# Openings of a hybrid attention and expert kernel: operands on VectorE, maxima sent by ScalarE, gate weights first

## Chip, cores and metric

The kernel runs on one core of a Trainium2 chip. The metric is the device time of one execution in microseconds (us). Times and rows are given as "before" where they belong to the kernel ahead of the change.

## What is computed

The input is 16 sequences of 256 tokens with 128 features. Ten sublayers follow each other. Each adds its result to x; the attention sublayers have 16 heads of dimension 8 (L1a: 64):

```
x = x + L0_attn_a(LN(x))                  # hyperbolic attention   (L0a)
x = x + L0_ffn(LN(x))                     # attention with rotation, then experts (F, MOE)
x = x + L0_attn_b(LN(x))                  # plain causal attention (L0b)
x = x + L0_ffn(LN(x))                     # (F, MOE)
x = x + L1_attn_a(LN(x))                  # wide attention (L1a)
x = x + L1_ffn(LN(x))                     # quantised linear layers (Q)
x = x + L1_attn_b(LN(x))                  # causal attention with biases (L1b)
x = x + L1_ffn(LN(x))                     # (Q)
```

The two parts that need telling are the hyperbolic scores and the expert layer:

```
q, k = q/|q| * s, k/|k| * s               # then the exponential map: sinh(nomin) * u / nomin
inner = -q_hyp[0] k_hyp[0] + sum(q_hyp[1:] k_hyp[1:])
scores = (1 - alpha) * (q.k)/sqrt(8) + alpha * (-(arccosh(max(-inner, 1 + 1e-6))**2) / curv)
y = softmax(causal(scores)) * spike_mask @ v

x = rmsnorm(src + attention) ; flat = x.reshape(S, 128)
shared = swiglu(flat @ W_shared_in) @ W_shared_out
g_probs = softmax(flat @ Wg_gate + group_bias)            # 2 groups of 4 experts
e_probs = softmax(logits of the chosen group's experts)   # the two best keep a weight w
out = x + shared + sum_e (swiglu(flat @ W1_shared) @ W2_experts[e]) * w[:, e]
```

## The kernel before

One launch runs all stages. Each is one block, at whose end all engines meet, so a stage begins when the one ahead of it is over, and it has an opening (weights loaded, buffers cleared, statistics of the first sequences, the first sequences worked up one by one) and then a steady part of one period per sequence. In the profile the stages lie at L0a 10.9 to 828.3, F to 1164.4, MOE to 1381.4, L0b to 1695.4, F to 2032, MOE to 2249, L1a to 2948.5, Q to 3041.5, L1b to 3364.8, Q to 3463.6. x stays in SBUF through all of them. VectorE computes means and variances with its statistics instruction, POOL raises the variance to the power −1/2 (L224, `moments_pool`), and normalises (`x_normalise`, L1417/L1419 in L0a, L475/L477 in the narrow stages).

**Stacks.** Scores of heads with dimension 8 would use few rows of PE. So q and k are split into three bf16 parts each (high by ScalarE, the rest by VectorE as a residual and by POOL's `split_parts`), written to `scratch` in DRAM by SP, and read back by SP as stacks, in which the products of the parts lie on different partitions (`qst`, `kst`; SP's `bounce`). Rows of the stacks that no DMA writes must be 0 or 1 and are set by a memset once a stage.

**Hyperbolic stage** (`hyperbolic_attention_stage`, L0a). Per sequence a normalised x is transposed (job "x", PE L1575, ScalarE L1686) and multiplied with all weights (two jobs "f", PE L1577, VectorE L1837). VectorE takes norms (L1879/L1880) and gates (L1867 to L1869), and POOL's `front_operands` computes sinh series, roots and the scaled operands in five pieces, 40 small operations (L1459 to L1522), between which ScalarE takes two roots (`inverse_roots`, L1703/L1705). Two jobs "s" transpose the operands (PE L1584/L1585), ScalarE takes the high part (L1690), VectorE the residual (L1842), POOL splits it (L1424/L1427), SP bounces. PE's inner products (L1614) go to ScalarE's logarithm. Sequences 0 and 1 are worked up before the loop (`jobs.first`): before the change x, f, f of sequence 0, then of "s", then x, f, f of sequence 1; from there `body(b, ...)` runs eight slots u per sequence, a table in `Jobs` says which job stands in which slot, and POOL's `hold(b, u)` opens each. The power for statistics of all later tiles stands on POOL before its first slot. POOL sets four key stacks of 96 x 4096 to zero at the start (L1434) and the values' padding (L1437/L1438); PE starts when all is set.

**Narrow stages** (`attention_stage`, L0b, F, L1b). Every sequence runs through frames; a frame has 8 slots, two sequences are ahead. A frame's scores (PE L630/L637) give row maxima (VectorE L754), which go transposed through PE to ScalarE, which copies them to `mT` (L721, read "m"), and SP sends two DMAs of them into the q stack, `maxima_in(j)`. Then PE makes the scores transposed (L651) with the maximum subtracted, and ScalarE takes exponentials (L688). POOL fills four key stacks with ones before its first split:

```
c(nc.gpsimd.memset(vp[i][:, :, :, 8:9], 1.0))
for i in range(NSTACK):
    nc.gpsimd.memset(kst[i][:, :, :], 1.0).then_inc(zeroed, 1)
```

In F the rotation adds roc and ros (VectorE L772/L774, POOL L484), ScalarE rounds the sum to its high part (L695, `high_part`) and POOL takes the residual (L490).

**Expert stage** (`moe_stage`). SP loads wa, wb, wso, w2, wg, bg, n1, n2 in that order, and all engines wait for the last landing. POOL normalises four sequences (L2023), PE turns them (L2050) into bank M, ScalarE copies (L2110), PE multiplies by the gate weights (L2059) into the same bank, VectorE reads the logits (L2147) and shifts them, ScalarE takes the gate exponentials (L2116/L2118), and then per sequence: up (PE L2067), SiLU (ScalarE L2126), product (VectorE L2281), down (PE L2075/L2081) and combine (VectorE L2218).

## Time and profile before

| | us |
|---|---|
| median of 3 runs | 3465.54 |
| lowest, highest | 3464.23, 3467.48 |
| the profiled execution | 3465.3 |
| its span | 3463.6 |

| engine | busy us | share |
|---|---|---|
| PE | 2719.6 | 79% |
| PEld | 1690.0 | 49% |
| DVE (VectorE) | 2339.5 | 68% |
| ACT (ScalarE) | 1825.5 | 53% |
| POOL (GpSimd) | 1796.9 | 52% |

The span is the time between the first and last recorded instruction, and the profiled execution took 1.7 us more. The mean granted clock of TensorE was 0.893. The shares are means over ten stages; what a changed opening costs is read in the timeline of that opening. A row has its start, its duration, the engine, the line of the kernel, the result and operands, and in brackets the idle time ahead of it with what ended it. SPq is SP's issuing of DMAs; PEld is the loading of PE's weights.

### The profile page before, as it was taken

What the parts mean: (1) busy time and instruction counts of PE and PEld (TensorE: products, weight loads), DVE (VectorE), ACT (ScalarE), POOL (GpSimd) and SP (SyncE); (2) the same over time, 40 slices, a digit from 0 to 9 for tenths busy, and PEclk for the clock granted to TensorE, in tenths of its full rate; (3) what the DMA queues carried; (4) which work ended last, traced back from release to release, by engine and by line L of the source; (5) the groups of instructions that cost most, each with busy time, mean ns of one, the idle gap of its engine ahead of it and who ended that gap; (6) DMA issues with size and microseconds to landing.
All of it is one profiled execution on the core that took longest, in us unless ns stands there. A gap on an engine that the chain in (4) does not pass through costs nothing. (4 is left out here: it accounts for less than half of the span.)

```text
span 3463.6 us, 66790 instructions
## 1 busy us (share of the span) xinstructions
PE 2719.6 (79%) x21298; PEld 1690.0 (49%) x21298; DVE 2339.5 (68%) x5667; ACT 1825.5 (53%) x4163; POOL 1796.9 (52%) x2679
## 2 busy tenths in 40 slices
PE   1666666665788798588678879979999999758877
PEld 0344444443344465244334446557777776624446
DVE  4788888885677488466367748866666665646655
ACT  0788888894466311255346631134445544625546
POOL 5677777776443110555544311055555555855547
PEclk9977877776799899699779989989999999869989
DMA  2222222221333000333133300010000000034310
GB/s 58 54 51 51 53 56 52 52 49 26 74 71 66 23 1 4 74 76 75 26 75 71 67 23 1 1 44 1 0 0 0 0 0 1 15 62 79 76 30 25
DMA packets 136043, 135.16 MB, mean 39 GB/s; under 512 B 25232, under 2 KB 114128, under 8 KB 135504
## 3 DMA queue, kind: packets, MB, share of 16 engines
q1 hardware_dynamic: 135760, 131.65, 17.5%
q8 instruction: 146, 2.39, 0.3%
q14 instruction: 137, 1.12, 0.1%
HBM read 90.14 MB, written 39.85 MB: 38 GB/s over the span
## 5 line engine op out<-in xcount | busy, mean ns | idle before, releaser
L754 DVE TENSOR_REDUCE s_negmax<-s_S 128x4 f32<-128x1024 f32 (+1 forms) x512 | 550.5, 1087 | 287.5 <-PE s_S L637 144.4
L688 ACT ACTIVATE s_probsT<-s_S 128x1024 f32<-128x1024 f32 (+1 forms) x512 | 466.3, 917 | 344.1 <-PE s_S L651 341.4
L957 POOL TENSOR_TENSOR s_probs<-s_probs,s_rinv 128x512 f32<-128x512 f32 (+1 forms) x128 | 188.2, 1471 | 250.1 <-DVE s_rinv L1211 247.5
L1100 ACT ACTIVATE s_probs<-s_S,s_negmax 128x256 f32<-128x256 f32 (+1 forms) x512 | 209.1, 433 | 147.4 <-DVE s_negmax L1201 147.4
L526 POOL TENSOR_SCALAR_AFFINE_SELECT s_probsT<-s_probsT 128x512 f32<-128x512 f32 x256 | 162.0, 637 | 235.9 <-ACT s_probsT L688 233.4
L224 POOL TENSOR_TENSOR rstd<-rstd,neghalf 128x8 f32<-128x8 f32 (+3 forms) x36 | 76.5, 2125 | 393.4 <-DVE rstd L206 343.3
L1750 ACT ACTIVATE s_probs<-s_probs,s_shift,s_SA 128x256 f32<-128x256 f32 (+1 forms) x512 | 236.9, 537 | 0.0
L651 PE MATMUL s_S<-s_qst,s_kst 51*128 51x256 bf16 (+1 forms) x2048 | 189.1, 266 | 58.0 <-DVE s_negmax L754 29.1
L2081 PE MATMUL s_Y<-s_w,s_hid 128*128 128x512 f32 x512 | 230.3, 592 | 0.0
L630 PE MATMUL s_S<-s_kst,s_qst 48*128 48x256 bf16 (+1 forms) x2048 | 196.5, 274 | 28.2 <-DMA s_kst<-scratch 21.4
L1201 DVE TENSOR_REDUCE s_negmax<-s_S 128x4 f32<-128x512 f32 (+1 forms) x128 | 122.4, 956 | 132.7 <-PE s_S L1043 129.6
L1651 PE MATMUL s_O<-s_probsT,s_vp 128*32 128x128 f32 x1536 | 84.2, 330 | 137.9 <-DVE s_probsT L1935 67.3
L569 PE MATMUL s_MA<-s_probsT,s_vp 128*32 128x256 f32 (+1 forms) x3072 | 187.0, 361 | 3.5 <-issue 2.7
L1912 DVE CUSTOM_DVE_ANT_0 s_probs<-s_zz,s_SE 128x256 f32<-128x256 f32 (+1 forms) x512 | 149.9, 346 | 35.2 <-PE s_SE L1617 33.9
L2218 DVE SCALAR_TENSOR_TENSOR s_acc<-s_Y,s_weight,s_acc 128x128 f32<-128x128 f32 x448 | 130.8, 344 | 43.1 <-PE s_Y L2081 39.1
L1895 DVE SCALAR_TENSOR_TENSOR s_zz<-s_zz,s_held 128x512 f32<-128x512 f32 (+1 forms) x128 | 144.8, 1131 | 21.3 <-POOL s_held L1534 17.4
L1605 PE MATMUL s_PT<-ident,s_probs 128*128 128x128 f32 x768 | 148.2, 346 | 1.3 <-ACT s_probs L1750 1.3
L1219 DVE COPY s_probsT<-s_PT 128x512 f32<-128x512 f32 x128 | 87.7, 685 | 89.1 <-PE s_PT L1024 89.1
L651 PEld LDWEIGHTS s_S<-s_qst,s_kst 51*128 51x128 bf16 x2048 | 61.1, 95 | 170.6 <-DVE s_negmax L754 67.2
L1614 PE MATMUL s_SI<-s_kst,s_qst 96*128 96x256 bf16 (+1 forms) x256 | 86.2, 429 | 71.2 <-DMA s_kst<-scratch 70.3
L1534 POOL TENSOR_SCALAR s_held<-s_logs 128x512 f32<-128x512 f32 (+1 forms) x128 | 110.3, 861 | 59.1 <-issue 43.9
L2081 PEld LDWEIGHTS s_Y<-s_w,s_hid 128*128 128x128 f32 x512 | 92.4, 190 | 91.8 <-issue 89.9
(333 smaller groups left out, 7493.6 us busy)
## 6 DMA issues: line engine op xcount, KB each, us to landing
scratch<-s_parts SPq DMA_DIRECT2D x192, 192.0 KB, 2.3
s_kst<-scratch SPq DMA_DIRECT2D x1152, 32.0 KB
s_qst<-scratch SPq DMA_DIRECT2D x768, 32.0 KB
s_qst<-scratch SPq DMA_DIRECT2D x192, 64.0 KB
X<-x SPq DMA_DIRECT2D x4, 512.0 KB, 6.3
s_qst<-s_mT SPq DMA_DIRECT2D x128, 12.0 KB
s_w<-moe_w SPq DMA_DIRECT2D x2, 1024.0 KB, 5.5
out<-X SPq DMA_DIRECT2D x4, 512.0 KB, 5.4
```

Source lines behind the costliest of these rows:

```text
L526: nc.gpsimd.affine_select(out=diag, in_=diag, compare_op=ALU.is_ge, fill=0.0, base=0, pattern=[[0, 2], [0, 2], [1, P]], channel_multiplier ...
L569: ins = nc.tensor.matmul(M[32 * h:32 * h + 32, q0:T], vp[j % 2][:, kt, HC * k + h, :], probsT[:, p % PRING, h % 2, kt * T:(kt + 1) * T - q ...
L630: ins = nc.tensor.matmul(out[:, hh, i * T:i * T + nk], qst[buf][r, 2 * c4 + i, t * P:(t + 1) * P], kst[buf][r, 2 * c4 + i, 0:nk], start=i ...
L651: ins = nc.tensor.matmul(out[:, hh, kt * T:(kt + 1) * T - q0], kst[buf][r, c, kt * P:(kt + 1) * P], qst[buf][r, c, q0:T], start=kt == 0, s ...
L688: nc.scalar.activation(probsT[:, p % PRING, :, 0:n], scores_view("e", p)[:, :, 0:n], ACT.Exp).then_inc(exp_done, 1)
L754: v_.tensor_reduce(out=negmax[:, j % 2, t, :, 2 * c4:2 * c4 + 2], in_=view, axis=AX, op=ALU.max, negate=True).then_inc(max_ready, 1)
L957: nc.gpsimd.tensor_tensor(pr, pr, rinv[:, r, :].unsqueeze(2).broadcast_to([P, HC, nk]), ALU.mult).then_inc(norm_done, 1)
L1100: ins = nc.scalar.activation(probs[:, r, h, 0:keys(u) * P], v[:, h // 2, h % 2, :], ACT.Exp, bias=negmax[:, r, h:h + 1], accum_out=rowsum[ ...
L1605: ins = nc.tensor.transpose(PT[kt][:, h * P:(h + 1) * P], probs[:, v % PRING, h, kt * P:(kt + 1) * P], g.ident[:, :])
L1750: ins = nc.scalar.activation(y, y, ACT.Exp, scale=sa, bias=shift[:, r, h:h + 1])
L1912: ins = v_.tensor_tensor_reduce(out=probs[:, r, h, 0:nk], in0=x[:, part], in1=SE[:, part], scale=1.0, scalar=MASKED, op0=ALU.add, op1=ALU. ...
L2081: ins = nc.tensor.matmul(Y[half][:, :], hid[:, b % 2, HK + kk, t * P:(t + 1) * P], w2[:, kk, half * 4 * P:(half + 1) * 4 * P], start=kk == ...
```

## The change

The change has three parts.

**1. Hyperbolic stage.** `front_operands` takes an engine and its library as arguments and moves out of POOL's program. VectorE calls it for all five pieces of sequence 0 and four of sequence 1; POOL keeps it for the rest. The four key stacks are set to zero by ScalarE, as a copy with scale 0 of a broadcast constant; SP waits for each stack, and PE waits for none. The order of the first jobs becomes x, f, f, s of sequence 0, x, f, f of sequence 1, s of the second half of sequence 0. The normalising of sequence 2 is done between POOL's two splits, and the power of the later statistics stands behind hold(0, 3). The early statistics cover 6 tiles rather than 4.

```
-        early, late = [("x", 0), ("f", 0), ("f", 1)], [("s", 0), ("s", 1)]
+        early = [("x", 0), ("f", 0), ("f", 1)]
+        first_jobs = [(*at, 0) for at in early] + [("s", 0, 0)] + [(*at, 1) for at in early] + [("s", 1, 0)]
...
+                    if j < 2:
+                        sp.wait_ge(stack_zeroed, 2 * j + kind + 1)
...
-                for i in range(2):
-                    for k in range(2):
-                        nc.gpsimd.memset(kst[i][k][:, :, :, :], 0.0).then_inc(zeroed, 1)
...
+                def zero_stack(i, k):
+                    out = kst[i][k][:, :, :, :].rearrange("p e c t -> p (e c t)").rearrange("p (n q) -> p n q", q=P)
+                    nc.scalar.activation(out, g.ident[0:KROWS, :].unsqueeze(1).broadcast_to([KROWS, 4 * T * NPAIR // (2 * P), P]),
+                                         ACT.Copy, scale=0.0).then_inc(stack_zeroed, 1)
+
+                zero_stack(0, 0)
...
                 for n, (kind, k, j) in enumerate(jobs.first):
                     read(kind, k, j, j, n)
...
+                    if (kind, k, j) == ("x", 0, 0):
+                        zero_stack(0, 1)
+                    if (kind, k, j) == ("f", 1, 0):
+                        sigmoid_exp(0, 0)
+                        inverse_roots(0, 0)
+                        zero_stack(1, 0)
+                    if (kind, k, j) == ("f", 1, 1):
+                        inverse_roots(0, 1)
+                    if (kind, k, j) == ("s", 1, 0):
+                        zero_stack(1, 1)
+                        sigmoid_exp(1, 1)
+                        inverse_roots(1, 0)
...
+                    if (kind, k, j) == ("f", 1, 0):
+                        norms(0, 0)
+                        gates(0)
+                        front_operands(dve, v_, 0, 0, 1)
+                    if (kind, k, j) == ("f", 1, 1):
+                        for piece in range(2, 6):
+                            front_operands(dve, v_, 0, 0, piece)
+                    if (kind, k, j) == ("s", 1, 0):
+                        norms(1, 1)
+                        gates(1)
+                        for piece in range(1, 5):
+                            front_operands(dve, v_, 1, 1, piece)
+
+                halves_vector(dve, g, st, g.X, LATER, 6)
```

In POOL's program the start of the stage read before (x_normalise of two sequences, the stacks, the values, the first operands of piece 1):

```order
L1417 TENSOR_TENSOR s_xc<-X,mean 128x256
L1419 TENSOR_TENSOR s_xs<-s_xc,rstd 128x256
L1417 TENSOR_TENSOR s_xc<-X,mean 128x256
L1419 TENSOR_TENSOR s_xs<-s_xc,rstd 128x256
L1434 MEMSET s_kst 96x4096 x4
L1437 MEMSET s_vp 128x1024
L1438 MEMSET s_vp 128x32
L1437 MEMSET s_vp 128x1024
L1438 MEMSET s_vp 128x32
L1468 TENSOR_SCALAR s_alpha<-s_alpha 128x2x16
```

and it now reads (L1532/L1534 normalise, L1549/L1550 set the values, L1539/L1542 split):

```order
L1532 TENSOR_TENSOR s_xc<-X,mean 128x256
L1534 TENSOR_TENSOR s_xs<-s_xc,rstd 128x256
L1532 TENSOR_TENSOR s_xc<-X,mean 128x256
L1534 TENSOR_TENSOR s_xs<-s_xc,rstd 128x256
L1549 MEMSET s_vp 128x1024
L1550 MEMSET s_vp 128x32
L1549 MEMSET s_vp 128x1024
L1550 MEMSET s_vp 128x32
L1539 TENSOR_SCALAR s_parts<-s_resid 128x512
L1542 TENSOR_TENSOR s_parts<-s_resid,s_parts 128x512
L1532 TENSOR_TENSOR s_xc<-X,mean 128x256
```

The stack memsets and the operands are gone, and the first splits follow the values' memsets.

**2. Narrow stages (F, L0b, F, L1b).** VectorE sets the key stacks 0 and 1 behind its first moments, POOL sets stacks 2 and 3 in the second frame. For the first four sequences ScalarE issues the two DMAs of the maxima behind its own copy; SP sends the rest.

```
+        OWN = 4
+
+        def maxima_are_in(eng, j):
+
+            if j < OWN:
+                eng.wait_ge(first_m_in, 32 * (j + 1))
+            else:
+                eng.wait_ge(m_in, 32 * (j - OWN + 1))
...
+                    if (f, r) == (FIRST_FRAME + 1, 5):
+                        for i in range(NSTACK // 2, NSTACK):
+                            nc.gpsimd.memset(kst[i][:, :, :], 1.0).then_inc(late_ones_made, 1)
...
+                        nc.scalar.activation(mT[:, j % 2, :], MA[0:48, 0:T], ACT.Copy).then_inc(ja_read, 1)
+                        if j < OWN:
+                            act.wait_ge(ja_read, A.past("m", 0, j))
+                            for hh in range(2):
+                                at = HALF * hh + ROWS
+                                act.dma_start(qst[j % NSTACK][at:at + MROWS, :, :],
+                                              mT[24 * hh:24 * hh + 24, j % 2, :]).then_inc(first_m_in, 16)
...
+                for i in range(NSTACK // 2):
+                    v_.memset(kst[i][:, :, :], 1.0).then_inc(ones_made, 1)
```

In POOL's program the opening of L0b read before (the last memset of the values, the stacks, then two sequences split):

```order
L519 MEMSET s_vp 128x32
L521 MEMSET s_kst 128x2048 x4
L495 TENSOR_TENSOR s_parts<-s_resid,s_zero 128x512
L498 TENSOR_TENSOR s_parts<-s_resid,s_parts 128x512
L495 TENSOR_TENSOR s_parts<-s_resid,s_zero 128x512
L498 TENSOR_TENSOR s_parts<-s_resid,s_parts 128x512
L475 TENSOR_TENSOR s_xc<-X,mean 128x256
```

and it now reads:

```order
L532 MEMSET s_vp 128x32
L508 TENSOR_TENSOR s_parts<-s_resid,s_zero 128x512
L511 TENSOR_TENSOR s_parts<-s_resid,s_parts 128x512
L508 TENSOR_TENSOR s_parts<-s_resid,s_zero 128x512
L511 TENSOR_TENSOR s_parts<-s_resid,s_parts 128x512
L553 MEMSET s_kst 128x2048 x2
L488 TENSOR_TENSOR s_xc<-X,mean 128x256
L490 TENSOR_TENSOR s_xs<-s_xc,rstd 128x256
```

Four memsets stood ahead of the first split; two stand behind the second split, ahead of the next normalising.

**3. Expert stage (twice).** The gate weights have a semaphore of their own and are loaded first, and SP waits for their landing before it issues the others. For the first four sequences turned x and logits alternate between banks M and SH. VectorE takes the first product ahead of the first piece of the probabilities.

```
+        gate_loads = [(n1, w["n1"]), (wg, w["wg"]), (bg, w["bg"])]
+        loads = [(wa, w["wa"]), (wb, w["wb"]), (wso, w["wso"]), (w2, w["w2"]), (n2, w["n2"])]
...
+            return SH if b < GROUP and b % 2 else M
...
-                for b in range(GROUP):
-                    turn_in(b)
-                    gating(b)
+                turn_in(0)
+                turn_in(1)
+                gating(0)
+                turn_in(2)
+                gating(1)
+                pe.wait_ge(w_in, 16 * len(loads))
+                up(0, wa, GA, silu_done, ga_ready)
+                turn_in(3)
+                gating(2)
+                gating(3)
```

In PE's program the stage's start read before (L2050 turns, L2059 gates, L2067 up, L2075 down):

```order
L2050 MATMUL s_M<-ident,XP 128x128 x2
L2059 MATMUL s_M<-s_wg,s_XPT 128x10 x2
L2050 MATMUL s_M<-ident,XP 128x128 x2
L2059 MATMUL s_M<-s_wg,s_XPT 128x10 x2
L2050 MATMUL s_M<-ident,XP 128x128 x2
L2059 MATMUL s_M<-s_wg,s_XPT 128x10 x2
L2050 MATMUL s_M<-ident,XP 128x128 x2
L2059 MATMUL s_M<-s_wg,s_XPT 128x10 x2
L2067 MATMUL s_GA<-s_XPT,s_wa 128x256 x4
L2050 MATMUL s_M<-ident,XP 128x128 x2
L2067 MATMUL s_GB<-s_XPT,s_wb 128x256 x4
L2059 MATMUL s_M<-s_wg,s_XPT 128x10 x2
L2067 MATMUL s_GA<-s_XPT,s_wa 128x256 x4
L2075 MATMUL s_SH<-s_wso,s_hid 128x128 x2
```

and it now reads (L2100, L2109, L2117, L2125):

```order
L2100 MATMUL s_M<-ident,XP 128x128 x2
L2100 MATMUL s_SH<-ident,XP 128x128 x2
L2109 MATMUL s_M<-s_wg,s_XPT 128x10 x2
L2100 MATMUL s_M<-ident,XP 128x128 x2
L2109 MATMUL s_SH<-s_wg,s_XPT 128x10 x2
L2117 MATMUL s_GA<-s_XPT,s_wa 128x256 x4
L2100 MATMUL s_SH<-ident,XP 128x128 x2
L2109 MATMUL s_M<-s_wg,s_XPT 128x10 x2
L2109 MATMUL s_SH<-s_wg,s_XPT 128x10 x2
L2100 MATMUL s_M<-ident,XP 128x128 x2
L2117 MATMUL s_GB<-s_XPT,s_wb 128x256 x4
L2109 MATMUL s_M<-s_wg,s_XPT 128x10 x2
L2117 MATMUL s_GA<-s_XPT,s_wa 128x256 x4
L2125 MATMUL s_SH<-s_wso,s_hid 128x128 x2
```

The first up product moved ahead of the last turn and the last two gate products, and the turns alternate between two banks.

## Rows read from the trace of the kernel before

**Rows 1.** windows, first expert stage: length, busy us and count of each engine, clock

```profile
1194.00:1242.00 48.00, 48.00 (x186) 30.56 (x185) 38.47 (x137) 8.55 (x12) 6.90 (x9) 1.00 0.00 1
```

**Rows 2.** timeline, start of L0a: start, duration, engine, line, operation, [idle before <-releaser]

```profile
16.62 13.97 POOL L1434 MEMSET s_kst<- 96x4096 bf16 x4
...
20.22 3.44 DVE L1821 TENSOR_SCALAR s_perodds<-s_curv 128x16 f32<-128x16 f32 x1
...
33.04 0.66 PE L1575 MATMUL s_M<-ident,s_xs 128*128 128x128 f32 x2 [33.04 <-POOL s_vp L1438]
```

**Rows 3.** timeline, L0a, operands of sequences 0 and 1

```profile
42.19 0.21 POOL L1468 TENSOR_SCALAR s_alpha<-s_alpha 128x32 f32<-128x32 f32 x1 [9.25 <-DVE s_SPK L1869]
...
58.65 0.32 POOL L1522 TENSOR_TENSOR s_ops<-s_squares,s_roots 128x64 f32<-128x64 f32 x1
...
70.08 0.92 SPq L57 DMA_DIRECT2D scratch<-s_parts  x2
...
83.86 0.61 PE L1614 MATMUL s_SI<-s_kst,s_qst 96*128 96x256 bf16 x2 [17.02 <-DMA s_kst<-scratch]
...
84.91 5.45 POOL L224 TENSOR_TENSOR rstd<-rstd,neghalf 128x32 f32<-128x32 f32 x1
...
94.91 0.69 DVE L1842 TENSOR_TENSOR s_resid<-s_M,s_parts 128x512 f32<-128x512 f32 x1 [13.25 <-issue]
```

**Rows 4.** windows, L0a, VectorE alone: the statistics of the later tiles

```profile
70.80:81.70 10.90, 9.13 (x39) 1.00 0.58 111
```

**Rows 5.** timeline, L0a, POOL behind hold (0,3)

```profile
111.27 0.21 POOL L1468 TENSOR_SCALAR s_alpha<-s_alpha 128x32 f32<-128x32 f32 x1 [4.15 <-DVE s_SPK L1869]
```

**Rows 6.** timeline, opening of L0b

```profile
1390.97 7.04 POOL L521 MEMSET s_kst<- 128x2048 bf16 x4
...
1391.33 0.69 DVE L785 TENSOR_TENSOR s_resid<-s_MD,s_parts 128x512 f32<-128x512 f32 x1 [7.29 <-ACT s_parts L704]
...
1397.98 1.04 POOL L495 TENSOR_TENSOR s_parts<-s_resid,s_zero 128x512 bf16<-128x512 f32 x1
...
1431.63 0.38 ACT L721 ACTIVATE s_mT<-s_MA 48x256 bf16<-48x256 f32 x1 [7.22 <-PE s_MA L595]
...
1436.94 1.52 SPq L57 DMA_DIRECT2D s_qst<-s_mT  x2
...
1441.50 0.50 PE L651 MATMUL s_S<-s_qst,s_kst 51*128 51x256 bf16 x4 [6.02 <-DMA s_qst<-s_mT]
```

**Rows 7.** timeline, opening of L1b

```profile
3052.21 0.47 DVE L781 SCALAR_TENSOR_TENSOR s_resid<-s_MD,s_bk,s_parts 128x256 f32<-128x256 f32 x1
...
3058.13 1.04 POOL L495 TENSOR_TENSOR s_parts<-s_resid,s_zero 128x512 bf16<-128x512 f32 x1
...
3101.76 0.50 PE L651 MATMUL s_S<-s_qst,s_kst 51*128 51x256 bf16 x4 [6.48 <-DMA s_qst<-s_mT]
```

**Rows 8.** timeline, opening of the first F

```profile
844.26 0.69 DVE L774 TENSOR_TENSOR s_ros<-s_MD,s_sinT 128x512 f32<-128x512 f32 x1 [2.17 <-PE s_MD L587]
...
846.71 1.28 POOL L484 TENSOR_TENSOR s_qkf<-s_roc,s_ros 128x512 f32<-128x512 f32 x1
...
893.50 0.66 PE L582 MATMUL s_MA<-ident,s_xs 128*128 128x128 f32 x2 [0.50 <-POOL s_xs L477]
...
906.36 0.62 ACT L695 ACTIVATE s_parts<-s_qkf 128x512 bf16<-128x512 f32 x1
...
911.97 0.66 PE L582 MATMUL s_MA<-ident,s_xs 128*128 128x128 f32 x2 [2.11 <-POOL s_xs L477]
```

**Rows 9.** timeline, opening of the first expert stage

```profile
1173.69 0.61 POOL L2023 TENSOR_TENSOR s_xc<-XP,rstd 128x256 f32<-128x256 f32 x1 [4.22 <-DMA s_n<-moe_n]
...
1185.10 0.18 DVE L2147 TENSOR_TENSOR s_logits<-s_M,s_bg 128x20 f32<-128x20 f32 x1 [2.34 <-PE s_M L2059]
...
1188.44 1.02 ACT L2126 ACTIVATE s_gate<-s_GA 128x1024 f32<-128x1024 f32 x1 [0.28 <-PE s_GA L2067]
...
1192.36 0.61 PE L2075 MATMUL s_SH<-s_wso,s_hid 128*128 128x128 f32 x4
```

More of the change, by code:

```diff
@@ L519, in _ @@
                     c(nc.gpsimd.memset(vp[i][:, :, :, 8:9], 1.0))
-                for i in range(NSTACK):
-                    nc.gpsimd.memset(kst[i][:, :, :], 1.0).then_inc(zeroed, 1)
                 def cut(p):
@@ L1322, in hyperbolic_attention_stage @@
                      (7, 0, "w", 1, -1), (7, 2, "o", 1, -1)],
-                    before_first(early + late, 1) + [(kind, k, 1) for kind, k in early])
+                    first_jobs)
         def after_front(j, kind, k):
@@ L1408, in _ @@
                 nc.gpsimd.memset(spare[:, :], 0.0).then_inc(t_copied[1], 1)
-                moments_pool(pool, g, st, tiles=FIRST)
+                moments_pool(pool, g, st, tiles=EARLY)
                 moments_done(pool, st)
@@ L1537, in _ @@
                 pool.wait_ge(setup, 17)
-                for piece in range(1, 6):
-                    front_operands(0, 0, piece)
-                for k in range(2):
-                    split_parts(0, 0, k)
-                for piece in range(1, 5):
-                    front_operands(1, 1, piece)
-                moments_pool(pool, g, st, 1, LATER)
-                moments_done(pool, st, 1)
+                split_parts(0, 0, 0)
                 x_normalise(2, 0)
+                split_parts(0, 0, 1)
                 def body(b, par):
@@ L1806, in _ @@
                 v_ = nc.vector
-                halves_vector(dve, g, st, g.X, FIRST)
-                moments_vector(dve, g, st, 1e-5, 2 * TT, tiles=FIRST)
+                halves_vector(dve, g, st, g.X, EARLY)
+                moments_vector(dve, g, st, 1e-5, EARLY.stop, tiles=EARLY)
                 dve.wait_ge(w_in, 16 * len(loads))
@@ L1938, in _ @@
                     read(kind, k, j, j, n)
-                    if (kind, k) == ("f", 1):
-                        norms(j, j)
-                        gates(j)
-                halves_vector(dve, g, st, g.X, LATER)
+                    if (kind, k, j) == ("f", 1, 0):
[11 more added lines that the diff above has]
+                halves_vector(dve, g, st, g.X, LATER, 6)
                 moments_vector(dve, g, st, 1e-5, NT + 2 * PAD, 1, tiles=LATER)
@@ L2034, in _ @@
                         moments_done(pool, st, turn)
-                        pool.wait_ge(w_in, 16 * len(loads))
+                        pool.wait_ge(gate_in, 16 * len(gate_loads))
                         for b in range(q * GROUP, (q + 1) * GROUP):
@@ L2041, in _ @@
                 pe = Engine(pe)
-                pe.wait_ge(w_in, 16 * len(loads))
+                pe.wait_ge(gate_in, 16 * len(gate_loads))
                 def turn_in(b):
@@ L2269, in _ @@
                 moments("in", 1, 2 * GT)
-                dve.wait_ge(w_in, 16 * len(loads))
+                dve.wait_ge(gate_in, 16 * len(gate_loads))
                 for b in range(GROUP):
@@ L2273, in _ @@
                 shift_logits(0)
+                dve.wait_ge(w_in, 16 * len(loads))
                 for b in range(NB):
@@ L2277, in _ @@
                         combine(b - 1, 0)
-                    beside(q, 2 * i)
+                        beside(q, 2 * i)
                     dve.wait_ge(gb_ready, b + 1)
@@ L2284, in _ @@
                         combine(b - 1, 1)
+                    else:
+                        beside(q, 0)
                     beside(q, 2 * i + 1)
```

205 lines of the change are left out of this document (106 added, 99 removed).

## The prediction, made before the changed kernel ran

> **What bounds the kernel now.** I read the shares and the slices first, then the windows of each stage's middle, then the timeline of each stage's first frames, since all three edits touch openings. PE is busy 79% of the span, VectorE 68%, so no engine bounds the whole; two stages can have different limits. In the middle of the expert stage one does: PE is busy 48.00 of 48.00 us [rows 1]. There a stage lasts as long as PE's work from its first expert matmul on, and an earlier start is kept. The attention stages run in steady periods, so what an opening saves is kept too, unless something else sets when the period begins. The question for each edit is therefore: which wait ends last in the opening, and what comes next once it is gone?
>
> **Hyperbolic opening (once).** POOL normalises sequences 0 and 1 and then, from 16.62, zeroes four key stacks for 13.97 us, and VectorE's small product L1821 takes 3.44 us in the same stretch. PE waits for POOL's zeroing of the values and starts at 33.04 [rows 2]. The hyperbolic operands come only then: POOL runs 40 operations for sequence 0 from 42.19 to 58.97, one per 0.42 us with waits. The last parts go out at 70.08, keys return and PE's first inner product starts at 83.86, the power of the later statistics takes POOL 5.45 us, and VectorE's next residual is at 94.91, after 13.25 us idle [rows 3].
>
> In the change PE needs only the first of the two normalisings, both of which end before 16.62, and the weights, which were there by then as well. I take 16.0, which is 17.0 us earlier. The steps from PE's start to the first operand (33.04 to 42.19, 9.15 us) lead to 25.1; ScalarE's zeroing and VectorE's constants lie in them, for which I add 1.5 (0 to 4). Piece 1 of the operands starts at 26.6.
> A VectorE operation of this size: 0.18 us [rows 9]; with the hand-over 0.25, my estimate, bounded above by POOL's 0.42 and below by 0.18. One zeroing by ScalarE, 4096 columns: four times the 128x1024 of 1.02 us [rows 9] is 4.1; by the slope from the 48x256 of 0.38 [rows 6] it is 3.6. I take 3.8.
> Now the chain: piece 1, 7 operations, to 28.5; roots 0.6 and zeroing 3.8, then ScalarE's parts and VectorE's residual, to 35.1; projections of sequence 1, to 40.3; pieces 2 to 5, 33 operations and two root waits, to 49.5; second job "s", to 52; norms and gates of sequence 1 behind ScalarE's last zeroing, to 56; 35 operations, to 65.8; statistics of 30 tiles, 10.2 by 10.9 for 32 [rows 4], to 76.0. Then VectorE takes the residual that was at 94.91. The other path there is the stacks: parts out at 54, and from parts to PE's inner product it was 13.8 us (70.08 to 83.86 [rows 3]), so 67.8: covered by VectorE. That gives 94.9 − 76.0 = **18.9**. The power, moved behind hold (0,3), takes about 5.1 us where POOL idled 4.15 [rows 5]: −1.0, less 0 at best. Sum here 18 (10.5 if VectorE needs 0.36 per operation; 24 if the waits hide and the power is free).
>
> What speaks against the move: L1821 took 3.44 us beside the POOL memset where a like one needs some 0.2, so the two engines do hold each other up [rows 2]. The Trainium skill ("SBUF — State Buffer", Who interferes with whom) says that a VectorE tensor_scalar in a two-port mode and a GpSimd operation lock each other out for a whole instruction, and that tensor_tensor with two SBUF inputs contends with GpSimd's reads; the trace's 3.44 us agrees for the first. In the change POOL does only value memsets, splits (0.6 to 1.2 us) and normalising beside the moved operations, so I take little for it; the rest is a rival.
>
> **Narrow attention, causal (L0b, L1b).** The residual is ready at 1392.02 but POOL is in its stack memset (7.04 us from 1390.97) and splits only at 1397.98. In the change VectorE fills two stacks, and POOL the two others one frame later, between a split and a normalising whose results wait for their own frame. Saved: 5.95. VectorE's two memsets are unseen: nothing if VectorE idles, 2 × 1.76 us at POOL's rate at most; they may hold the first residual up by 0.6 (0 to 2.1). The maxima are in SBUF at 1432.01, SP is busy with stack transfers until 1436.94, and PE starts at 1441.50, on that DMA. ScalarE issues at about 1432.4: saved 4.6, and 1.0 lost where ScalarE's two issues (SP's pair 1.52 us [rows 6]) delay its exponentials. For L0b **9.0**. L1b's own rows give 5.4 for the memset (3052.68 to 3058.13) and 4.8 for the maxima, whose wait also ends on the DMA at 3101.76 [rows 7]: **8.7**.
>
> **Narrow attention with rotation (F, twice).** The same edit meets another bound. The sine product ends at 844.95 and POOL adds at 846.71: 1.75 is won, not 5.95. It isn't kept: sequence 4 goes to PE at 893.50, released by POOL's normalising, which doesn't move with the maxima. And ScalarE is on the path here: mT is copied at 906.08 and high_part at 906.36, on which POOL's next rounding and then PE's 911.97 rest [rows 8]. An issue pair of 1.5 us between the two delays that: 0.9 for the first sequence, 1.2 for three more, less the 1.75 and a bit: **−2.5 each, slower** (+1.75 if it is all absorbed, −3.6 if nothing is).
>
> **Expert stage (twice).** POOL starts normalising at 1173.69, after 4.22 us idle on the last weight's DMA. With its three small loads first it starts 4.2 earlier. Two banks let the turns of two sequences alternate. The last logits come at 1185.10 now, my estimate is 2.3 earlier; behind them stand the table load, SiLU at 1188.44, and PE's first down product at 1192.36 [rows 9]. PE waits for the large weights before its first up product; they land near 1177, before it. PE's own order puts the same matmuls before the down product, so it starts at about 1189.8. From there PE is full, so **+2.5 each**; at most 4.2, at worst −1, if the larger loads, now issued after a landing, arrive later than PE wants them.
>
> **Sum.** 18 + 9.0 + 8.7 + 2 × 2.5 − 2 × 2.5 = 35.7; some 36. Against the profiled execution's 3465.3, which stands 0.24 below the median of the runs: 3429.3, and I forecast 3429.
>
> **Rivals.**
> A, the forecast: 3429. Chance 0.60.
> B, VectorE pays POOL's pace: 75 moved operations at 0.35 instead of 0.25, +7.5 to 8: 3437. For it: the 3.44 us of L1821. Against: POOL has little to do there. 0.12.
> C, F absorbs ScalarE's issues: neither loss occurs and some of 1.75 is kept, 7.4 better: 3421.5. For it: POOL's gaps in F. Against: PE's 911.97 did wait for POOL. 0.13.
> D, the maxima that ScalarE issues land no earlier, since the stack transfers already issued by SP fill the same engines: the two causal stages lose 2 × 4.7: 3438.5. For it: when the maxima are ready SP is still issuing stack transfers, for five us more. Against: PE went on 4.56 us after SP's issue of the maxima, with all those transfers ahead of it. 0.10. The Trainium skill ("DMA: Bandwidth & Descriptors", Issuing engines are not separate DMA queues) says that DMAs of several issuers interleave on the same engines and that a second issuer saves only issue time. It is issue time that I count on, and no run before shows which.
> E, slower: an issue pair costs ScalarE far more than SP's 1.52 us. It sits in 16 frames (4 stages × 4). My losses above for a pair of 1.5 us come to some 11 to 13 over the 16, that is 16 × 1.5 less what hides (11). With a pair of L us the loss is about 16 L − 11, against 36 + 11 = 47 of gains without it: from L = 3.65 on the kernel is slower; at L = 5 it is 69 − 47 = 22 slower, 3487. For it: no ScalarE issue is in the trace. Against: the like on SP is 0.77 each. 0.02.
> F, no more than no change, because hidden things take the place of each: 3465. Against: four waits with named releasers go. 0.02.
>
> **How the numbers follow.** A measurement of this kernel can tell some 0.2% (7 us) from no change. A to D are all faster by more: 0.96; F is the same, 0.02; E slower, 0.02. Range: its low end is C with the better half of the opening's bound, 3421.5 − 7 = 3414; its high end is D and B together, 3446. Some 0.15 is left outside, for E, F and what exceeds both bounds.
>
> **What would show it.** PE's first matmul at about 16, the first VectorE operand near 26.6, one per 0.25 us; the residual of 94.91 near 76, and the stage ending 18 us earlier, at 810. In L0b and L1b the first split right behind the residual, and the first transposed scores 9 us earlier relative to the stage's start. F longer by 2 to 3 us each, with ScalarE's issue pair ahead of high_part. The expert stage's first down product 2.5 us earlier. Wrong it would be if stacks and not VectorE ended the opening (PE's inner product waiting beyond 76), if operand operations took 0.35, if the maxima's landing didn't move, or if F got shorter.

## The result and the profile after

The changed kernel's median is 3440.26 us (3434.46 to 3447.14, 4 runs) against 3466.35 us before, a ratio of 0.9928 with a 95% interval of 0.9915 to 0.9940: 26 us faster, where 36 were forecast. Timed again beside the experiments it had 0.9936 (0.9923 to 0.9950). Its profiled execution took 3434.46 us, the fastest of the four, with a span of 3432.7.

The length of each stage, from its first DMA issue to the next stage's, in the one profiled execution of each kernel:

| stage | before | after | difference | forecast |
|---|---|---|---|---|
| L0a | 817.7 | 800.8 | −16.9 | −18 |
| F | 336.1 | 345.4 | +9.3 | +2.5 |
| MOE | 216.8 | 213.8 | −3.0 | −2.5 |
| L0b | 314.4 | 304.1 | −10.3 | −9.0 |
| F | 336.4 | 342.3 | +5.9 | +2.5 |
| MOE | 218.5 | 212.7 | −5.8 | −2.5 |
| L1b | 319.2 | 309.8 | −9.4 | −8.7 |

The stages left out differ by 0.5 or less. (L1b of before is taken to the last stage's first load, at 3360.8, not to 3364.8.) The same code differs by up to 7 us per stage from one execution to another (L0a as in the changed kernel took 797.8 to 804.9 over ten profiles, MOE as before the change 216.8 to 219.2 in four), so in this table only the two F stand clearly off the forecast; averages over more profiles stand in the section on the forecast. In the table the other terms add up to 45 us saved; the two F took 15 of them back.

**Hyperbolic stage.** Timeline of the changed kernel, L0a (columns as in rows 2):

```profile
15.88 0.66 PE L1595 MATMUL s_M<-ident,s_xs 128*128 128x128 f32 x2 [15.88 <-POOL s_xs L1534]
...
16.86 3.60 ACT L1698 ACTIVATE s_kst<-ident 96x4096 bf16<-96x4096 f32 x1
...
26.77 0.18 DVE L1420 TENSOR_SCALAR s_alpha<-s_alpha 128x32 f32<-128x32 f32 x1
...
48.47 0.22 DVE L1474 TENSOR_TENSOR s_ops<-s_squares,s_roots 128x64 f32<-128x64 f32 x1
...
65.72 0.61 PE L1634 MATMUL s_SI<-s_kst,s_qst 96*128 96x256 bf16 x2 [15.79 <-DMA s_kst<-scratch]
...
74.36 0.69 DVE L1876 TENSOR_TENSOR s_resid<-s_M,s_parts 128x512 f32<-128x512 f32 x1
...
86.63 5.45 POOL L224 TENSOR_TENSOR rstd<-rstd,neghalf 128x30 f32<-128x30 f32 x1
...
92.23 0.22 POOL L1420 TENSOR_SCALAR s_alpha<-s_alpha 128x32 f32<-128x32 f32 x1 [0.15 <-POOL rstd L224]
```

PE starts at 15.88 (forecast 16.0), the first operand at 26.77 (26.6), the last of sequence 0 ends at 48.7 (49.5), and the residual that stood at 94.91 [rows 3] is at 74.36 (76.0). A VectorE step takes 0.18 to 0.23 with one every 0.26, a zeroing by ScalarE 3.60. PE's inner product waits for the keys until 65.72 and is not the later path. POOL's power now delays its operands: 92.23, 19.0 us earlier than before's 111.27 [rows 5], and the gate of the last sequences still comes 20.2 us earlier (788.95 before, 768.74 after). The stage ends only 17 us earlier, because of its drain (the last sequences, beside which no new one is worked up). Windows of the drain, 25 us after that gate, first before, then after (the length, then busy us and count of PE, PEld, VectorE, ScalarE and POOL; the granted clock is the third number from the end):

```profile
813.95:818.95 5.00, 3.77 (x52) 2.93 (x52) 3.18 (x13) 3.76 (x8) 3.00 (x8) 1.00 0.00 0
818.95:823.95 5.00, 2.99 (x43) 2.07 (x43) 1.73 (x6) 1.54 (x4) 0.00 (x0) 1.00 0.01 3
```

```profile
793.74:798.74 5.00, 3.56 (x36) 2.77 (x40) 2.83 (x12) 1.31 (x3) 3.01 (x8) 0.50 0.00 0
798.74:803.74 5.00, 4.05 (x42) 3.11 (x34) 1.47 (x4) 2.12 (x5) 0.00 (x0) 0.72 0.00 0
```

Before, TensorE had the granted clock 1.00 (2.4 GHz) through these ten us, after it 0.50 (1.2 GHz) and 0.72, with nothing changed in the drain's code, and 3 of the 20 us were lost. The other profiles of the same stage agree. In all ten the gate comes at 768.7 to 770.9, and the drain behind it takes from 39.3 us (high_part_slot5, clock 1.00 in these ten us, before's 39.6) to 45.6 (after_again, f_by_sp and f_busy_copy, clock 0.50). All three profiles of the old stage have 1.00 there, and one of the ten of the new; why is open.

**Rotated stage F.** Timeline of one frame, before, then after (ACTq is ScalarE's issuing; `<-issue` means that the profile shows nothing that the engine waited for, and here it was issuing):

```profile
925.99 0.38 ACT L721 ACTIVATE s_mT<-s_MA 48x256 bf16<-48x256 f32 x1 [0.38 <-PE s_MA L595]
...
926.27 0.62 ACT L695 ACTIVATE s_parts<-s_qkf 128x512 bf16<-128x512 f32 x1
...
926.39 1.51 SPq L57 DMA_DIRECT2D s_qst<-s_mT  x2
...
931.88 0.41 PE L582 MATMUL s_MA<-ident,s_xs 128*128 128x128 f32 x2 [0.68 <-POOL s_xs L477]
```

```profile
911.08 0.38 ACT L735 ACTIVATE s_mT<-s_MA 48x256 bf16<-48x256 f32 x1 [0.38 <-PE s_MA L609]
...
911.49 1.49 ACTq L57 DMA_DIRECT2D s_qst<-s_mT  x2
...
913.09 0.63 ACT L709 ACTIVATE s_parts<-s_qkf 128x512 bf16<-128x512 f32 x1 [1.63 <-issue]
...
913.79 1.16 POOL L503 TENSOR_TENSOR s_resid<-s_qkf,s_parts 128x512 f32<-128x512 f32 x1 [7.17 <-ACT s_parts L709]
...
918.71 0.66 PE L596 MATMUL s_MA<-ident,s_xs 128*128 128x128 f32 x2 [2.08 <-POOL s_xs L490]
```

Before, the high part (L695) comes 0.28 us after the maxima's copy. After, ScalarE issues two DMAs for 1.49 us between them and the high part (L709) is 2.01 behind the copy, so POOL's rounding and normalising move, and PE's next transpose waits 2.08 us instead of 0.68. That was forecast. What wasn't is the next thing in the windows, before and after:

```profile
932.00:934.00 2.00, 1.76 (x12) 0.95 (x13) 1.23 (x2) 0.65 (x2) 0.30 (x1) 1.00 0.39 117
```

```profile
919.00:921.00 2.00, 1.98 (x9) 1.05 (x8) 1.05 (x1) 0.38 (x1) 0.14 (x1) 0.50 0.31 91
921.00:923.00 2.00, 2.00 (x15) 0.71 (x17) 0.87 (x2) 0.43 (x1) 0.00 (x0) 0.50 0.38 98
927.00:929.00 2.00, 2.00 (x28) 0.83 (x27) 1.43 (x3) 1.67 (x4) 1.47 (x2) 1.00 0.55 74
```

Behind the longer wait TensorE's clock is at 0.50 for four us and more, where it had stayed at 1.00, and PE is the busiest engine of the frame (15.3 of 17.4 us). So a delay of 1.7 us costs the frame up to 4. The trace of before already had this one frame earlier: PE had waited 2.11 us until 911.97 [rows 8], and that step took 19.9 us where the steady ones take 17.4. Its window:

```profile
912.00:914.00 2.00, 1.97 (x8) 1.10 (x9) 0.78 (x1) 0.38 (x1) 0.40 (x1) 0.50 0.44 132
```

**Causal stages.** L0b:

```profile
1373.64 1.76 DVE L766 MEMSET s_kst<- 128x2048 bf16 x1 [0.42 <-DVE mean L208]
...
1381.34 1.04 POOL L508 TENSOR_TENSOR s_parts<-s_resid,s_zero 128x512 bf16<-128x512 f32 x1 [1.26 <-DVE s_resid L808]
...
1413.53 0.38 ACT L735 ACTIVATE s_mT<-s_MA 48x256 bf16<-48x256 f32 x1 [5.17 <-PE s_MA L609]
...
1413.93 1.52 ACTq L57 DMA_DIRECT2D s_qst<-s_mT  x2
...
1419.22 0.43 PE L665 MATMUL s_S<-s_qst,s_kst 51*128 51x256 bf16 x4 [2.40 <-DMA s_qst<-s_mT]
...
1431.14 1.50 ACTq L57 DMA_DIRECT2D s_qst<-s_mT  x2
...
1432.74 1.51 ACT L702 ACTIVATE s_probsT<-s_S 128x768 f32<-128x768 f32 x2 [1.63 <-issue]
```

VectorE's memsets take 1.76 us each, as POOL's did, ahead of its residual. The first split is 10.7 us after the stage's start, where it was 16.5. The first transposed scores wait for the maxima until 1419.22, 5.3 us after ScalarE's issue: 48.6 us into the stage, and 60.05 before. So ScalarE's DMA did land earlier behind its copy. The second sequence's pair (1431.14) holds up an exponential by 1.63.

**Expert stage.**

```profile
1161.72 0.61 POOL L2072 TENSOR_TENSOR s_xc<-XP,rstd 128x256 f32<-128x256 f32 x1
...
1168.43 2.07 PE L2117 MATMUL s_GA<-s_XPT,s_wa 128*128 128x256 f32 x4 [0.74 <-DMA s_n<-moe_n]
...
1174.18 0.18 DVE L2206 TENSOR_TENSOR s_logits<-s_SH,s_bg 128x20 f32<-128x20 f32 x1 [0.68 <-PE s_SH L2109]
...
1181.54 0.61 PE L2125 MATMUL s_SH<-s_wso,s_hid 128*128 128x128 f32 x4
```

POOL normalises 4.9 us into the stage (9.0 before), the last of the four logits ends 17.5 us in (20.6 before), the first down product starts 24.7 in (27.7 before), and the stage is 3.0 shorter. PE waits 0.74 us for the large weights at its first up product.

### The profile page after: what moved, and what is told of

Its sections match the earlier page's. It is cut to its first block and busy times, and to the rows that moved or that the text cites. A ratio compares the mean times of both kernels' runs of the same rounds, so it can differ in the third digit from the quotient of the medians.

```text
span 3432.7 us, 66821 instructions
## 1 busy us (share of the span) xinstructions
PE 2723.1 (79%) x21298; PEld 1692.8 (49%) x21298; DVE 2365.7 (69%) x5750; ACT 1838.2 (54%) x4167; POOL 1744.3 (51%) x2592
## 3 DMA queue, kind: packets, MB, share of 16 engines
q1 hardware_dynamic: 134896, 131.25, 17.7%
## 5 line engine op out<-in xcount | busy, mean ns | idle before, releaser
L224 POOL TENSOR_TENSOR rstd<-rstd,neghalf 128x8 f32<-128x8 f32 (+5 forms) x36 | 76.4, 2122 | 391.7 <-DVE rstd L206 343.2
L644 PE MATMUL s_S<-s_kst,s_qst 48*128 48x256 bf16 (+1 forms) x2048 | 195.2, 273 | 23.6 <-DMA s_kst<-scratch 14.5
L1929 DVE SCALAR_TENSOR_TENSOR s_zz<-s_zz,s_held 128x512 f32<-128x512 f32 (+1 forms) x128 | 144.0, 1125 | 22.2 <-POOL s_held L1559 18.3
```

Source lines behind the costliest of these rows:

```text
L644: ins = nc.tensor.matmul(out[:, hh, i * T:i * T + nk], qst[buf][r, 2 * c4 + i, t * P:(t + 1) * P], kst[buf][r, 2 * c4 + i, 0:nk], start=i ...
```

## Experiments

Each was timed beside the kernel before on one chip. Of the frames of a narrow stage I give the distance in us from the stage's start to the copy of the first maxima, and the steps from each copy to the next.

| kernel | ratio to before | interval | F, first; steps | L0b, first; steps |
|---|---|---|---|---|
| before | | | 53.9; 23.6, 19.9, 17.4, 17.4 | 50.2; 21.6, 14.5, 16.2 |
| after | 0.9928 | 0.9915–0.9940 | 53.0; 24.6, 22.1, 21.4, 20.7 | 42.9; 17.2, 16.8, 16.2 |
| f_by_sp | 0.9878 | 0.9860–0.9895 | 52.3; 24.0, 19.9, 17.4, 17.4 | 44.7; 18.1, 18.2, 16.2 |
| f_busy_copy | 0.9920 | 0.9904–0.9937 | 53.0; 22.4, 21.3, 20.2, 18.8 | 45.2; 18.2, 18.3, 16.2 |
| f_defer | 0.9856 | 0.9840–0.9873 | 54.1; 21.8, 18.9, 17.4, 17.4 | 44.3; 16.5, 19.5, 16.2 |
| high_part_slot5 | 0.9874 | 0.9857–0.9892 | 55.3; 20.6, 15.8, 17.6, 17.6 | 44.8; 17.7, 15.8, 16.2 |
| own_one | 0.9871 | 0.9854–0.9887 | 55.1; 22.6, 18.9, 17.4, 17.4 | 43.9; 18.3, 14.5, 16.2 |
| ones_alone_all_sp | 0.9878 | 0.9861–0.9896 | 53.9; 22.2, 19.0, 17.4, 17.4 | 45.3; 22.3, 14.5, 16.2 |
| combined | 0.9845 | 0.9831–0.9858 | 54.1; 21.4, 15.8, 17.2, 17.4 | 44.0; 17.6, 17.1, 16.2 |
| l0a_alone | 0.9947 | 0.9930–0.9963 | | |
| experts_alone | 0.9972 | 0.9957–0.9988 | | |
| gate_first_one_bank | 0.9974 | 0.9963–0.9985 | | |
| l0a_operands_pool | 0.9920 | 0.9903–0.9937 | | |

**f_by_sp.** F's maxima back with SP.

```
-        OWN = 4
+        OWN = 0 if rope else 4
```

> The changed kernel with one thing put back: in the two rotated stages (F) SP sends all maxima again; L0b and L1b keep ScalarE's. Theory (ScalarE's pair of issues stands ahead of the high part, POOL's split, the next transpose, and TensorE's clock falls in the longer gap): each F gets back to some 1 to 2 us below the 336 us of before, so against the changed kernel -9 and -7, about 3424 (span 3417). Rival (F is longer because of the ones set late by POOL or the memsets by VectorE): F stays at 342 to 345 and the time at 3438 to 3442.

Measured: 3425.70 us; F 334.9 and 332.1 instead of 345.4 and 342.3. The steps are about before's again. The theory holds: all that F lost, and 15 of the kernel's microseconds, hang on those eight pairs of issues. The late ones of POOL cost F nothing.

**l0a_alone**, the kernel before with the new hyperbolic stage only.

> The kernel before with part 1 (hyperbolic stage) alone. Theory: the loop runs 20 us earlier than before and stays so, the stage is 17 to 20 us shorter (3446 to 3449). Rival (some of the 17 us belongs to what the other parts changed): less than 14 us.

Measured: 3451.38 us where before was 3469.37, 18 us less. The 17 us of the stage belong to part 1.

**experts_alone**, the kernel before with the new expert stage only.

> The kernel before with part 3 (expert stage) alone. Theory: 3 us from each stage, 6 in all, 3460. The profile of the changed kernel has 3.0 and 5.8 for the two; rival: the second stage's 5.8 is real in both, 10 us, 3456; or the gain is lost in the clock and nothing is measured.

Measured: 3461.05 where before was 3469.37, so 8 us; the interval reaches from 4 to 15. The profile has 2.9 and 5.0 for the two stages. The forecast had 5 for both.

**ones_alone_all_sp**: the ones' new places, all maxima with SP.

```
-        OWN = 4
+        OWN = 0
```

> The changed kernel with SP sending all maxima in all four narrow stages; what is left of part 2 is the ones set by VectorE and, later, POOL. Theory: F as in the run above, 335; L0b and L1b lose the maxima's 4.6 but keep the memset's 5: each some 5 us below before and 4 to 5 us above the changed kernel, so the whole is 3424 + 9 = 3433. Rival (ScalarE's maxima land no earlier): L0b and L1b as in the changed kernel, 3424.

Measured: 3428.69, 3 us above f_by_sp where 9 were expected, and the intervals overlap. F is 333.2 and 331.6, near the 335 expected. The frames of L0b tell more: without ScalarE's maxima the step to the second copy is 22.3, with them 18.1, so 4 us are won, as forecast; but the next step is then 18.2 instead of 14.5. These 3.7 can't all be put down to the second sequence's pair: the 14.5 had the granted clock 1.00, the 18.2 had 0.91. In L1b, at a clock of 1.00, that step took 15.9 with the pair (changed kernel), and 14.5 (before), 14.6 (own_one) and 15.6 (combined) without it.

**f_busy_copy**: F's maxima with SP, and in the place of each of the first four pairs a copy by ScalarE into a tile that nobody reads.

```
+                        if rope and j < 4:
+                            act.wait_ge(idle_done, j)
+                            nc.scalar.activation(idle[:, :].rearrange("p (n q) -> p n q", q=P),
+                                                 g.ident[:, :].unsqueeze(1).broadcast_to([P, 12, P]), ACT.Copy
+                                                 ).then_inc(idle_done, 1)
```

> SP sends the maxima in F (as in f_by_sp), but ScalarE copies 128x1536 (some 1.5 us, into a tile that nobody reads) behind the maxima of the first four sequences, where the changed kernel has its issues. Theory (the high part comes 1.5 to 1.7 us later, PE's next transpose waits 2 us, TensorE's clock falls to 0.50 there and each of these frames is 2 to 4 us longer): F as long as in the changed kernel, +6 to +10 over f_by_sp in each, 3438 to 3442. Rival (it's ScalarE's DMAs that cost, by landing late or by the path they take, not its time): F as in f_by_sp, 3426.

Measured: 3441.45, a ratio of 0.9920, the changed kernel's within the interval. Its F stages are 339.9 and 342.3, so +5.0 and +10.2 over f_by_sp where +6 to +10 were expected. The copy takes 1.47, and the high part follows it, 1.66 behind the start of the maxima's copy (2.01 with the issues):

```profile
912.19 0.38 ACT L736 ACTIVATE s_mT<-s_MA 48x256 bf16<-48x256 f32 x1 [0.38 <-PE s_MA L610]
...
912.47 1.47 ACT L739 ACTIVATE s_idle<-ident 128x1536 bf16<-128x1536 f32 x1
...
913.85 0.62 ACT L710 ACTIVATE s_parts<-s_qkf 128x512 bf16<-128x512 f32 x1
```

and TensorE's clock falls at the same place of the frame, ten us behind the copy (window as above):

```profile
922.00:924.00 2.00, 2.00 (x20) 0.68 (x20) 0.32 (x1) 1.02 (x1) 0.00 (x0) 0.50 0.36 98
```

So some 1.5 us of ScalarE ahead of the high part are enough for most of F's loss, with no DMA of ScalarE's in it. Two frames of this run, the fourth step of each F, part the delay from the clock:

```profile
932.42:951.19 18.77, 15.28 (x160) 7.49 (x159) 12.62 (x17) 12.44 (x18) 7.31 (x11) 1.00 0.32 62
1797.02:1817.37 20.35, 16.86 (x160) 8.04 (x160) 12.62 (x17) 12.44 (x18) 7.31 (x11) 0.92 0.30 60
```

In both PE waits 2.07 us for its transpose. In the first the clock stays at 1.00, and the step is 18.8, which is 1.4 above the steady 17.4: the delay alone. In the second it falls, PE is busy 1.6 us longer with the same matmuls, and the step is 20.4. A wait of that length therefore does not always lower the clock, but a lower clock costs the frame as much as the delay does.

**f_defer**: in F ScalarE issues behind the high part.

```
-                            act.wait_ge(ja_read, A.past("m", 0, j))
-                            for hh in range(2):
...
+                            if rope:
+                                pending.append(j)
+                            else:
+                                send(j)
...
                         high_part(f + FRONT)
+                    while pending:
+                        send(pending.pop())
```

> The changed kernel, but in F ScalarE issues the maxima behind the high part instead of ahead of it. Theory (only the high part's delay matters): F returns to about f_by_sp's 335 and 332, perhaps 1 us longer each through its exponentials, 3426 to 3430. Rival (the issue costs wherever it stands): F at 342 to 345, 3438 to 3442.

Measured: 3420.37 (0.9856), F 334.1 and 333.9. The same eight issues cost nothing one instruction later, so neither the path nor the landing of ScalarE's DMAs is what F paid for.

**high_part_slot5**: with SP's maxima, F's high part one slot earlier.

```
-                    if r == (6 if rope else 1) and f + FRONT < NB:
+                    if r == (5 if rope else 1) and f + FRONT < NB:
                         high_part(f + FRONT)
```

> f_by_sp with F's high part one slot earlier on ScalarE, ahead of the maxima's copy. Theory (POOL idles 5 us on the high part in each frame, PE waits 0.7 us on the normalising behind it and more in the first frames): PE's wait of 0.68 goes in the steady frames and 2 us in the early ones, so 3 to 10 us less from each F, 3410 to 3420. Rival (a steady frame is bounded by PE and DVE, 15.3 of 17.4 busy, or the exponentials that come later take it back): no change, 3426; or slower, if the high part's wait holds up the exponentials, 3430 to 3440.

Measured: 3423.87, no clear gain over f_by_sp, with F at 333.0 and 332.5; the 3 to 10 us less per F did not come. Both halves of it show in the frames: the early steps are 20.6 and 15.8 instead of 24.0 and 19.9, and a steady frame is 17.6 instead of 17.4, ten times and more. The theory held for the early frames and the rival for the steady ones.

**own_one**: with SP's maxima in F, ScalarE sends only the first sequence's in L0b and L1b.

```
-        OWN = 4
+        OWN = 0 if rope else 1
```

> f_by_sp with only the first sequence's maxima sent by ScalarE in L0b and L1b. Theory (the 4.6 us come from the first sequence alone, later maxima find SP free): same as f_by_sp or 1 to 2 us better, 3424 to 3426. Rival (SP is still late for sequences 1 to 3): 2 to 4 us per stage longer, 3430 to 3434.

Measured: 3422.63, its interval overlaps f_by_sp's. In its frames of L0b it has both, the early first step (18.3) and the short second (14.5). The second can't be put down to this edit alone: combined, below, has the same code there and a step of 17.1, at a granted clock of 0.90 instead of 1.00.

**combined**: own_one, and the early slot for the high part in F's first frames alone.

```
-                    if r == (6 if rope else 1) and f + FRONT < NB:
+                    if r == ((5 if f < 2 else 6) if rope else 1) and f + FRONT < NB:
```

> The changed kernel, with SP sending all maxima in F and all but the first sequence's in L0b and L1b, and F's high part one slot earlier in the frames before f = 2 only. Theory (the early frames of F lose 5 us by the earlier slot, as in high_part_slot5, the steady ones keep 17.4 instead of 17.6, and the causal openings take own_one's 18.3 and 14.5): own_one less 3 to 5 us for each F, 3413 to 3417. Rival (the clock gives it back in the drains): 3420 to 3424.

Measured: 3409.59 us (3404.58 to 3414.30), below the forecast, a ratio of 0.9845, faster than the kernel before and the changed one, whose 3442.58 was taken beside it. F is 329.3 and 330.4. In these frames the high part stands ahead of the maxima's copy by 2.3 us:

```profile
884.34 0.65 ACT L709 ACTIVATE s_parts<-s_qkf 128x512 bf16<-128x512 f32 x1
...
886.62 0.38 ACT L735 ACTIVATE s_mT<-s_MA 48x256 bf16<-48x256 f32 x1 [0.38 <-PE s_MA L609]
```

**after_again**, the changed kernel beside combined.

> The changed kernel once more, beside the others on this chip: 3436 to 3443.

Measured: 3442.58; its F are 345.5 and 342.9.

**l0a_operands_pool**: the changed kernel with the 75 operand operations of sequences 0 and 1 on POOL.

```
+                front_operands(pool, nc.gpsimd, 0, 0, 1)
                 split_parts(0, 0, 0)
                 x_normalise(2, 0)
+                for piece in range(2, 6):
+                    front_operands(pool, nc.gpsimd, 0, 0, piece)
                 split_parts(0, 0, 1)
+                for piece in range(1, 5):
+                    front_operands(pool, nc.gpsimd, 1, 1, piece)
...
-                        front_operands(dve, v_, 0, 0, 1)
...
```

> The changed kernel, but the operands of the first two sequences of the hyperbolic stage on POOL, as before the change; the stacks stay with ScalarE. Theory (VectorE's 0.26 a step against POOL's 0.42, the chain runs through all 75 operations, but VectorE's statistics of 9 us then lie beside POOL's work): 75 x 0.16 = 12 us less 9 us of statistics, so the loop begins 3 us later than in the changed kernel, some 3443; most of the 20 us came from the memsets. Rival (the statistics don't overlap, or POOL's other work is in the way): 9 to 13 us later, 3450.

Measured: 3439.78 (0.9920), L0a 801.2: the changed kernel's. The timeline:

```profile
26.88 0.22 POOL L1420 TENSOR_SCALAR s_alpha<-s_alpha 128x32 f32<-128x32 f32 x1 [7.42 <-DVE s_SPK L1908]
...
51.28 0.32 POOL L1474 TENSOR_TENSOR s_ops<-s_squares,s_roots 128x64 f32<-128x64 f32 x1
...
73.52 0.69 DVE L1881 TENSOR_TENSOR s_resid<-s_M,s_parts 128x512 f32<-128x512 f32 x1 [4.20 <-issue]
```

POOL ends the operands of sequence 0 at 51.60, 2.9 us behind VectorE's 48.69, but the residual is at 73.52, 0.8 earlier than in the changed kernel, since VectorE's statistics now run beside POOL's operations. The theory's 3 us later was wrong in the other direction, and its main point holds: the move to VectorE, the most conspicuous piece of the change, is worth nothing that can be seen. The memsets off POOL, PE's earlier start, the new order of the first jobs and the power's new place make the 17 us together; I didn't part these four.

**gate_first_one_bank**: the kernel before with the gate loads first and the waits on them, with one bank and the old order.

```
+        gate_loads = [(n1, w["n1"]), (wg, w["wg"]), (bg, w["bg"])]
+        loads = [(wa, w["wa"]), (wb, w["wb"]), (wso, w["wso"]), (w2, w["w2"]), (n2, w["n2"])]
...
+                load_weights(sp, gate_in, gate_loads)
                 load_weights(sp, w_in, loads)
```

> The kernel before, with the three gate loads first in the expert stages, their own semaphore, and PE's, POOL's and VectorE's waits on it; one bank, the order of PE and VectorE as before. Theory (POOL's 4.2 us of waiting was on the path, and the banks add little): logits 4 us earlier less a landing that comes later, 2 to 3 us for each stage, 3463 to 3465 where before is 3469. Rival (the banks and the order make it): within 1 us of before, and experts_alone's 8 us come from those.

Measured: 3455.18 where before was 3466.08 (0.9974), the same as experts_alone's 0.9972. The expert stages are 212.9 and 212.5. Its first down product starts 23.8 and 23.4 us into the stages, experts_alone's 24.8 and 24.5. The order of the loads, with the waits on them, makes all of the gain; two banks and the new order of PE and VectorE add nothing that can be seen.

## Why the forecast was right or wrong

The direction and the range were right. The sum was not right in its parts: the step on F failed in its size, the expert term was half of what came, and the second error hides part of the first. Rivals B to F didn't come (in C the stages F absorb the issues; they absorbed nothing).

The same code recurs in many of the profiled kernels, so each stage can be averaged over more than one execution (number of executions in brackets):

| stage | old code | new code | difference | forecast |
|---|---|---|---|---|
| L0a | 818.1 (3) | 801.9 (10) | −16.2 | −18 |
| F, each | 335.8 (8) | 344.9 (6) | +9.1 | +2.5 |
| MOE, each | 218.4 (4) | 213.3 (22) | −5.0 | −2.5 |
| L0b | 315.3 (4) | 307.3 (7) | −8.1 | −9.0 |
| L1b | 320.7 (4) | 311.7 (7) | −9.0 | −8.7 |

With F and MOE counted twice these differences add up to 25 us saved, and the medians differ by 26.

- *Hyperbolic stage, 18:* 16.2 on average, 18 by l0a_alone. The chain was right in its places, within 1.7 us at the residual. It didn't have the clock in the drain, which took 3 of 20 in this profile, and it put the operands' move to VectorE on the path; on POOL they end the opening at the same time. Rival B missed: a step took 0.26.
- *F, "an issue pair of 1.5 us between the two delays that: 0.9 for the first sequence, 1.2 for three more", −2.5 each:* the failed step. The place was right, high part behind the issues, and the pair took 1.49. But the cost of a pair was 1 in the first frame and 2.2, 4.0 and 3.3 in the next (the steps after against before, first F), and F grew by 9.1 on average. With SP's maxima and the ones in their new places (f_by_sp, own_one, ones_alone_all_sp) F averages 333.3, which is 2.5 below before. So the edit to the ones won 2.5 where 1.75 was put, and the four pairs cost 11.5 where 4.5 was put. f_busy_copy shows most of the cost with a mere copy and f_defer shows it gone. Of the third frame's 4.0, 1.7 is the later high part; the other 2.3 lie between PE's transpose and the next copy, 13.8 us where it was 11.5, and there the clock is at 0.50. The clock behind a longer wait of PE was left out of the sum altogether, though the trace of before had it (the 19.9 step). The bound of −3.6 "if nothing is absorbed" took the delay itself for the worst, and its own terms, 0.9 and three times 1.2, already add up to 4.5.
- *L0b and L1b, 9.0 and 8.7:* 8.1 and 9.0 on average, though between executions both vary by some 5. The memset gave 5.8, as forecast. Rival D missed: PE went on 4.2 us closer behind the maxima's copy (9.9 before, 5.7 after). The delay of exponentials, put at 1.0, lies near that where the clock stayed at 1.00 (0.3 to 1.4 in L1b's second step); longer steps came with a lower clock, and the two aren't parted.
- On what ScalarE's issues win. In L0b the first sequence's maxima stood behind SP's other issues. In F they did too, but only the first sequence's; later ones SP issued at once (926.39, right behind the copy). The rows, before, then after:

```profile
889.06 1.63 SPq L57 DMA_DIRECT2D s_qst<-s_mT  x2
```

```profile
876.98 0.66 PE L596 MATMUL s_MA<-ident,s_xs 128*128 128x128 f32 x2 [5.91 <-POOL s_xs L490]
```

SP issued 6.2 us behind the end of the copy (882.82), ScalarE at once. PE got the maxima 3.9 us closer behind their copy, and it won nothing: the next transpose waited for POOL's normalising, 65.6 us into the stage, where it had stood at 64.9. That is what the prediction said of F ("It isn't kept"), and this part held. The Trainium skill ("DMA: Bandwidth & Descriptors", Issuing engines are not separate DMA queues) says that a second issuer saves only time on the sequencer. The trace agrees: what was saved is SP's delay, 4.2 us in L0b, and where SP was free nothing could be.

- *Expert stage, 2.5 each:* 5.0 each, twice the forecast. From the first down product on the stage takes 189.1 us before and in most executions after (190.3 at most), so an earlier start is kept, as the prediction had it. But before the change that product starts 27.7 to 30.1 us into the stage in four executions, and with the new code 23.0 to 25.5 in 22. The forecast started from the 27.7 of one execution and expected the last of the first four logits 2.3 us earlier; on average they came some 4 earlier, which is near the 4.2 that POOL had waited. The credit to the two banks was wrong.
- *The sum:* 26 by the medians against 36. On average F's excess is 13 us (18 against 5), L0a, L0b and L1b together fall short by 2, and the experts give 5 back that were not forecast. That the result lies no further from the forecast is luck to the extent of these 5. The chances of A to D add up to 0.95, not 0.96.

## What to carry to other kernels

Before an issue of DMAs is moved to another engine, look at what stands right behind it on that engine and who waits for it: the same eight pairs cost 15 us ahead of the high part and nothing behind it. A delay on the path to PE is to be priced as a range, from the delay alone (1.4 us in the frame with the clock at 1.00) to the delay with the lower clock behind it (up to 4.0). A start that is read from one execution is one draw, so look at the same stage in every profile at hand. And undo the pieces of an opening one by one: the piece with the most code (75 operations moved, two banks) can be worth nothing beside a memset or a load order.
